# The states of a head pair as 8 products of 64 rows instead of 16 of 32

## The diff under test

For each 128 tokens, `states` issues one product for each head, with 64 columns of `BTK` as weights and 64 rows of output, instead of two for each head with 32. The moving operand `XW` is the same. The values that are computed are the same.

```diff
                 for sub in range(NSUB):
-                    for jn in range(4):
-                        base = j * 64 + (jn // 2) * 16
-                        i = mm(psN3[jn * 32:(jn + 1) * 32, :, 1 + 2 * sub:3 + 2 * sub],
-                               BTK[:, sub, jn * 32:(jn + 1) * 32],
+                    for h in range(2):
+                        base = j * 64 + h * 16
+                        i = mm(psN3[h * NS:(h + 1) * NS, :, 1 + 2 * sub:3 + 2 * sub],
+                               BTK[:, sub, h * NS:(h + 1) * NS],
                                XW[:, sub, base:base + 32].rearrange("p (a c) -> p a c", c=2), start=True, stop=True)
```

## The program it belongs to

```python
Y_diag = jnp.einsum('bclhn,bcshn,bhcls,bcshp->bclhp', Cc, Bc, Lmat, Xc)
decay_states = jnp.exp(A_cum[..., -1:] - A_cum)
states = jnp.einsum('bclhn,bhcl,bclhp->bchpn', Bc, decay_states, Xc)
def step(S, inp):
    s_c, d_c = inp
    prev = S
    S = S * d_c[..., None, None] + s_c
    return (S, prev)
_, prevs = jax.lax.scan(step, S0, (st, dcs))
Y_off = jnp.einsum('bclhn,bchpn,bhcl->bclhp', Cc, prevs, jnp.exp(A_cum))
```

## Where the time went without the edit

| what | value |
|---|---|
| time, median of 3 runs | 1769.69 us (1768.78 to 1770.62) |
| time of the profiled execution | 1766.25 us |
| its span | 1764.4 us |
| PE (TensorE) busy | 1640.6 us, 93% |
| DVE (VectorE) busy | 1371.8 us, 78% |
| ACT (ScalarE) busy | 1328.4 us, 75% |
| POOL (GpSimd) busy | 1194.4 us, 68% |
| mean granted TensorE clock | 0.98 |

### Its profile

The page is one execution under the profiler, slowest core; times in us unless marked ns, Lnnn a source line. Parts: engine busy times, 40 slices in busy tenths (PEclk is TensorE's granted clock), DMA queues, the critical chain, the costliest instruction groups (busy, mean ns, idle before and its releaser), DMA issues.

```text
span 1764.4 us, 83285 instructions
## 1 busy us (share of the span) xinstructions
PE 1640.6 (93%) x36194; PEld 1341.1 (76%) x36194; DVE 1371.8 (78%) x2637; ACT 1328.4 (75%) x2398; POOL 1194.4 (68%) x1194
## 2 busy tenths in 40 slices
PE   3787999999999999999999999999999999999984
PEld 2676878778787887878787787878778787887772
DVE  4687778778787877878787887878788787877775
ACT  5876878777877877788787777878777877877761
POOL 2455576867767686776768677676867767687751
PEclk8899999999999999999999999999999999999995
DMA  7000203112031211303121120312113031211211
GB/s 168 21 23 19 81 24 87 27 41 76 22 88 29 78 35 28 89 20 89 30 82 31 33 85 19 89 30 79 34 28 87 21 89 29 62 41 28 77 53 41
DMA packets 174084, 92.98 MB, mean 53 GB/s; under 512 B 78617, under 2 KB 169498, under 8 KB 173722
## 3 DMA queue, kind: packets, MB, share of 16 engines
q1 hardware_dynamic: 172452, 87.28, 17.9%
q10 hardware_dynamic: 1270, 0.38, 0.1%
HBM read 51.43 MB, written 36.18 MB: 50 GB/s over the span
## 4 chain that ended last, share of the span: by engine, by line
PE 58%; DVE 12%; ACT 12%; POOL 11%; issue 6%; DMA 1%; SPq 0%; ACTq 0%; POOLq 0%; DVEq 0%
PE ps L1490 29%; PE ps L1545 6%; PE ps L1473 5%; PE ps L1522 4%; DVE TAP L567 4%; ACT TAP L1183 3%; PE ps L1533 3%; POOL BB L912 3%; PE ps L1560 3%; PE ps L1633 2%; POOL CC L912 2%; PE ps L1565 2%; ACT BB L1175 2%; PE ps L1613 2%; DVE BB L564 1%
## 5 line engine op out<-in xcount | busy, mean ns | idle before, releaser
L1490 PE MATMUL ps<-UT,WALL 128*128 128x260 f16 x6912 | 867.3, 275 | 34.5 <-DVE TAP L567 30.9
L1490 PEld LDWEIGHTS ps<-UT,WALL 128*128 128x128 f16 x6912 | 647.5, 98 | 159.4 <-DVE TAP L567 46.8
L912 POOL TENSOR_TENSOR BB<-BB,TAP 128x512 f32<-128x512 f32 x256 | 327.1, 1278 | 279.6 <-DVE TAP L567 274.0
L912 POOL TENSOR_TENSOR CC<-CC,TAP 128x512 f32<-128x512 f32 x256 | 326.6, 1276 | 123.8 <-DVE TAP L567 123.6
L567 DVE SCALAR_TENSOR_TENSOR TAP<-ps,PAR,TAP 128x512 f32<-128x512 f32 x544 | 403.7, 742 | 0.0
L1175 ACT ACTIVATE BB<-ps,PAR 128x512 f32<-128x512 f32 x256 | 199.2, 778 | 241.4 <-PE ps L1490 241.4
L1183 ACT ACTIVATE TAP<-ps,PAR 128x512 f32<-128x512 f32 x544 | 373.0, 686 | 0.0
L564 DVE SCALAR_TENSOR_TENSOR CC<-ps,PAR,CC 128x512 f32<-128x512 f32 x256 | 191.8, 749 | 162.1 <-ACT TAP L1183 161.6
L564 DVE SCALAR_TENSOR_TENSOR BB<-ps,PAR,BB 128x512 f32<-128x512 f32 x256 | 191.8, 749 | 94.8 <-ACT TAP L1183 88.4
L1175 ACT ACTIVATE CC<-ps,PAR 128x512 f32<-128x512 f32 x256 | 201.2, 786 | 46.3 <-PE ps L1490 44.9
L1545 PEld LDWEIGHTS ps<-CC,BB 64*64 64x64 f32 x8192 | 145.4, 134 | 70.7 <-issue 70.7
(11 more groups left out here) (174 smaller groups left out, 2128.1 us busy)
## 6 DMA issues: line engine op xcount, KB each, us to landing
yo_d<-YSB SPq DMA_DIRECT2D x256, 64.0 KB
LNU<-in_L_attn_u SPq DMA_DIRECT2D x16, 512.0 KB
yd_d<-YSB SPq DMA_DIRECT2D x256, 32.0 KB
EU<-ecs_d SPq DMA_DIRECT2D x32, 256.0 KB
YDO<-yo_d SPq DMA_DIRECT2D x128, 64.0 KB
EU<-in_L_attn_u SPq DMA_DIRECT2D x16, 512.0 KB, 4.2
out<-XRB SPq DMA_DIRECT2D x32, 256.0 KB, 2.2
YDO<-yd_d SPq DMA_DIRECT2D x30, 256.0 KB
```

The source lines that it names most:

```text
L912: g_.tensor_tensor(dst, dst, TAP[tile][:, :], ALU.add).then_inc(f_pool.sem, 1)
L1490: i = mm(dst, w[:, k, wp, :], utp[:, k, up, cols], start=n == 0, stop=n == KT * len(PARTS) - 1, skip_group_check=quadrant)
```

## Expected

The prediction took TensorE as the bound where the change acts: some 0.07 us saved per pair, 18 us in all, of which about 11 us would arrive at a 58% share, giving 1758 us, between 1744 and 1772.

## On the chip

The kernel now needs 0.68% more time.

The kernel became slower: 1782.01 us (median of 4 runs, 1780.32 to 1783.39) against 1769.24 us before (1768.03 to 1770.62, 4 runs). The ratio is 1.0068 with an interval of [1.0052, 1.0084], and the difference is 12.8 us. The granted clock does not make it: at a mean granted clock of 0.976 to 0.978 the kernel before took 1767.0 to 1772.3 us (4 of the 8 runs beside the experiments) and the changed kernel 1780.3 to 1783.4 us (all 4).

A forecast was written before the change was run, and what follows sets the result against it.

The forecast's parts named there:

- the first part: TensorE, states: first record's start to last one's; if a half keeps a quarter's 33 ns spacing, it stays at 0.26 us.
- the pause: TensorE, states to decays: 0.12 us shrinks to about 0.05 us with both in halves, saving 0.07 us per pair.
- The rival that came true: States: 64-column weight loads no longer hidden, 49 ns per record, 0.13 us more per pair, about 1789 us; slower chance 0.12.
- how much arrives: TensorE's 58% of the chain of waits lets about 11 us of the 18 us saved reach the kernel time.
- The predicted gain: States on TensorE: some 0.07 us saved per pair, 18 us in all, about 11 us of kernel time.

## Afterwards

### Why the prediction was wrong

**The main cause.** The kernel became slower because a product of `states` now loads 64 columns of weights into one half of TensorE's array, and the load paces the half: 55 ns per load, where a quarter needed 31 ns for 32 columns. Each place (quarter or half) still gets 8 loads per head pair, so the starts of the states' records spread over 0.435 us instead of 0.261. With 48 columns per load (and so 48 rows of results) and everything else of the changed kernel kept, the load took 42 ns per half and the kernel 1761.6 us instead of 1782.0. With half of the moving columns, and half of the results, it stayed at 1781.8 us. With the products of each head issued in a row, so that neighbours go to the same half, it took 1823.8 us, so the halves do work side by side.

The Trainium skill, "TensorE: Matmul & The Clock Gate", section "LDWEIGHTS (loading the stationary operand)", has the load grow with its columns, at columns / 1.2 ns; that gives an estimate of 27, 40 and 53 ns for 32, 48 and 64. The traces agree to 2 to 4 ns (31, 42 and 55). By the starts of the matmul records a place takes 34, 45 and 58 ns, 5 to 7 ns above the page.

**The step that failed.** The prediction added up two parts of the states: from the first record's start to the last one's, and the pause from there to the decays. It said that if a half keeps the spacing of a quarter, 33 ns by the matmul records, the first part stays at 0.26 us. It had counted records per place (8 and 8) and not what each carries. The half took 58 ns by the same records, and the first part grew by 0.17 us.

A warning stood in the trace: the scores, which load 64 columns of the same type, take a load every 13.7 ns in four places, 55 ns per place, while the states had 31 ns. It was no proof, since the scores also stream 64 columns where the states stream 32, and the first line of outputs, which loads 16 columns and streams 64, has a record every 54 ns in each place. The run with half of the moving columns is what put the states' 55 ns down to the load.

**The rival that came true.** The prediction named as its strongest way to the other side that the load of 64 columns is no longer hidden, at an estimated 49 ns per record and 1789 us, and gave 0.12 to a slower kernel. The mechanism was this one. The price per record was too low (58 ns measured), and the time too high because the rival kept the pause between states and decays, which in fact shrank; that 1789 lies near 1782 is in part two errors that cancel.

**The step that held: the pause.** The prediction read 0.07 of the 0.12 us between states and decays as the price of a change of the column split, and expected 0.05 us once both lines split into halves. It measured 0.055 us. The pause was also taken away by itself: in the kernel before, with the decays moved ahead of the states so that the states stand beside lines that split as they do, the pause behind the states fell to 0.01 us and the kernel took 1757.4 us against 1768.6, 0.74% less. The Trainium skill, "TensorEngine Tiling (Array Packing)", section "Key Properties", says that changing the tiling mode drains the engine. The traces agree, with 0.12 and 0.165 us at changes and 0.01 to 0.055 us without. A change of the row split has its pause too: between the scores (64 rows) and the states (128 rows) of the changed kernel, both in halves of the columns, 0.164 us pass. The traces show the length of the pause and not what the engine does in it.

**The step that held roughly: how much arrives.** TensorE had 58% of the chain of waits, and the prediction let 58% of its gain through. From the states to the next projection the changed kernel needs 1.40 us instead of 1.32, which is 20 us over 256 pairs, and 12.8 us (62%) arrived. With the products of each head issued in a row it was 0.33 us per pair more than before, 84 us, of which 55 us (65%) arrived; for the decays moved ahead, 0.09 us per pair less, 23 us, of which 11.2 us (49%) arrived; for 48 columns of weights, 0.10 us less than in the changed kernel, 26 us, of which 20 us (80%) arrived. All are read from one slot, so the shares are rough, and 49 to 80% is a wide range around 58%.

**The sum.** Per pair: 0.17 us more for the loads, 0.065 us less for the pause, and about 0.03 us less for the lines behind (0.91 us from the decays to the next projection, 0.94 before). The last term, which the prediction did not have, lies in the decays: from their first record to the outputs 0.32 us pass, 0.35 before. In the changed kernel their first weight load starts at 811.04 us, ahead of the first record at 811.07; before, both start at 802.22. That the load started ahead because no change of split stood between is a reading that no run tests. The predicted gain was real, and the loads cost more than twice as much.

### What to carry to other kernels

Before merging small products into fewer wide ones, take the spacing of the weight loads, multiply it by the number of places that work side by side, and ask what that becomes with the new number of weight columns; half as many products in half as many places gains nothing if each loads twice as much. Another line of the same kernel that already has the wide form can show the price, if it also streams as many columns; otherwise a run with fewer streamed columns tells the two apart. Where short lines with different splits alternate, order them so that equal splits stand together: here that alone was worth 11 us without touching a product.

### What the runs showed of the hardware

With 16 instead of 32 moving columns the products of `states` that load 64 columns of weights took the same time (1781.8 and 1782.0 us): the streamed columns were free behind the load. That turns with the shape: the first line of outputs loads only 16 columns and streams 64, and a place takes 54 ns for each of its records.

TensorE started work of a later line between the records of an earlier one, where the kernel's source gives the two different places, so it did not work its list strictly in order. With the products of each head issued in a row, three decays records start among the last states records at 816.97 to 817.14 us; in the kernel before with the decays moved ahead of the states, a record of the second outputs line starts at 809.51 us, ahead of the last record of the first at 809.52. The Trainium skill, "TensorE: Matmul & The Clock Gate", section "The mechanism", describes matmuls as starting strictly in program order. These recorded starts differ from it, and the measurement decides.
